# Attention values: mixing by V per tile instead of mixing inputs and then applying the V weights

### What does this kernel compute?

```python
# x: (8, 512, 128); one sequence per core. All float32.
xn = layernorm(x)
s  = causal_attention(xn) @ out_w.T + out_b           # one head, 128 wide, 512 keys
y  = xn
for i in range(6):                                     # six layers
    u = shift_tokens(y)                                # half of the features moved by one token
    q, k, v = split(u @ Wqkv[i], 3)                    # 16 heads of 64 each
    q, k = l2norm(q) * qs, l2norm(k) * ks              # then rotary embedding with scales
    attn = softmax(8 * q @ k2.T + mask)                # windows of 32 tokens, keys: own and last window
    y = (attn @ v2) @ Wo[i] + y
    u = shift_tokens(y)
    a, gate = split(layernorm(u) * g + b @ W1[i] + b1, 2)   # inner width 341
    y = (a * gelu(gate)) @ W2[i] + b2 + y
out = x + s * silu(y)
```

### Which lines change?

Q, K and V are now all projected per tile: `values_in` makes V in two halves of 512 columns, ScalarE copies it to `v_sb`, DMAs spread it over windows in `v2` (7 transfers per tile and 6 for a layer's first, of 64 or 128 KB, against 10 and 8 of 32 or 64 KB), and `values` multiplies V of each head and window by the fp32 probabilities: 64 products of 64 rows by 64 columns with 32 moving columns, which go to four quarters of the array in turn. The row transposes, `mix`, the copies of `mixed`, and the low part of the probabilities are gone. The V weights are split into high and low parts with those of Q and K, in pieces of 768 columns where there were 512; output and FFN weights are loaded from step 2 of a layer on, in 8 pieces. The second half of K is turned by VectorE from PSUM; GpSimd turns only Q's second half. The order of the work on every engine, and the banks of the ring, are laid out anew.

```diff
-WVO = HD + PAIRS * C
-WVO_PIECES, WF_PIECES = 8, 4
+WO = PAIRS * C
+WQKV = 3 * HD
+WCOLS = WQKV // 4
+WO_PIECES, WF_PIECES = 4, 4
...
-LATE = NT - 1
+LATE = NT - 2
...
+            def duplicate_values(n, r):
+
+                if not valid(n):
+                    return
+                sp.wait_ge(v_ready.sem, v_ready.of(n, r + 1))
+                if n:
+                    sp.wait_ge(valued.sem, valued.of(n - 1, 2))
                 else:
...
+                to, cols = D * r, slice(512 * r, 512 * r + 512)
+                this, last = v_sb[:, n % 2, cols], v_sb[:, (n - 1) % 2, cols]
+                done = s_v2[r]
+                if n % NT:
+                    sp.dma_start(flat(v2[to:to + W, 0]), last[P - W:P]).then_inc(done, 16)
+                sp.dma_start(flat(v2[to + W:to + 2 * W, 0]), this[0:W]).then_inc(done, 16)
+                for w in range(1, WPT):
+                    if w != 2 * r + 1:
+                        sp.dma_start(flat(v2[to:to + 2 * W, w]), this[W * (w - 1):W * (w + 1)]).then_inc(done, 16)
+
...
-                if (s + 1) // NT + 1 < DEPTH and c % 2 == 0:
-                    load_split((s + 1) // NT + 1, (s + 1) % NT, c // 2)
+                if (s + 1) // NT + 1 < DEPTH and c < 3:
+                    load_split((s + 1) // NT + 1, (s + 1) % NT, c)
                 if c == 1 and s % NT == 0 and layer + 1 < DEPTH:
                     load_rotary(layer + 1)
-                if s < 2:
-                    for k in range(3 * c, 3 * c + 3) if s == 0 else ():
-                        load_output(0, k) if k < WVO_PIECES else load_ffn(0, k - WVO_PIECES)
-                elif s >= LATE:
-                    layer, k = (s - LATE) // NT + 1, (s - LATE) % NT * 4 + c
-                    if layer < DEPTH and k < WVO_PIECES:
+                if s == 0:
+                    for k in range(2 * c, 2 * c + 2):
+                        load_output(0, k) if k < WO_PIECES else load_ffn(0, k - WO_PIECES)
+                elif s >= LATE and c % 2 and (s - LATE) // NT + 1 < DEPTH:
+                    layer, k = (s - LATE) // NT + 1, (s - LATE) % NT * 2 + c // 2
+                    if k < WO_PIECES:
                         load_output(layer, k)
-                    elif layer < DEPTH and k < WVO_PIECES + WF_PIECES:
-                        load_ffn(layer, k - WVO_PIECES)
+                    else:
+                        load_ffn(layer, k - WO_PIECES)
                 if s == NT and c == 3:
...
-                turned_product(nc.gpsimd, n, g, 512, raw[:, g, :]).then_inc(turned.sem, 1)
+                    pool.wait_ge(joined.sem, joined.of(n - 1, RAW + 1))
+                turned_product(nc.gpsimd, n, RAW, 512, raw[:]).then_inc(turned.sem, 1)
...
-                turn(s + 3, 1)
-                next_weights_low(s + 3)
-                join(s + 3, 1)
-                normalise(s + 3)
-                probabilities(s + 2)
-                turn(s + 4, 0)
-                next_rotary(s + 3)
-                deviations(s + 1)
-                join(s + 4, 0)
+                join(s - 5, 1)
+                normalise(s - 5)
+                next_rotary(s - 2)
+                turn(s - 4)
+                deviations(s - 7)
+                probabilities(s - 6)
+                join(s - 4, 0)
+                next_weights_low(s - 5)
...
+            def values_copy(n, j):
+                if not valid(n):
+                    return
+                job = ("V", n, j)
                 if n >= 2:
...
+                    act.wait_ge(s_v2[j], 16 * v2_dmas(n - 1))
+                    act.wait_ge(valued.sem, valued.of(n - 2, 2))
+                evacuate(job, v_sb[:, n % 2, 512 * j:512 * j + 512], bank_of(job)[:], v_ready)
...
-                if c % 2 == 0:
+                if c == 2 * RAW + 1:
+                    dve.wait_ge(raw_ready.sem, raw_ready.of(n, 1))
+                else:
                     dve.wait_ge(squared.sem, squared.of(n, c + 1))
-                else:
-                    dve.wait_ge(raw_ready.sem, raw_ready.of(n, g + 1))
                 tab = rot[:, n // NT % 2, :, n % NT, g, :]
                 bank, heads = pj[c % 2], H // 2
                 last = nc.vector.tensor_tensor(t1[:, n % 2, g, h:h + 512].rearrange("p (h d) -> p h d", h=heads),
                                                bank[:].rearrange("p (h d) -> p h d", h=heads),
                                                tab[:, 0].unsqueeze(1).to_broadcast([P, heads, D]), ALU.mult)
-                if c % 2 == 0:
-                    last = turned_product(nc.vector, n, g, 0, bank[:])
+                if c != 2 * RAW + 1:
+                    last = turned_product(nc.vector, n, g, h, bank[:])
                 last.then_inc(roped.sem, 1)
...
+                variances(s - 3)
+                rope(s, 2)
+                standardise(s - 3)
+                affine(s - 3)
+                rope(s, 3)
+                maxima(s - 1)
+                sums_of_squares(s)
+                gated_values(s - 3, 0)
+                gated_values(s - 3, 1)
+                gated_values(s - 3, 2)
+                scale(s - 1)
+                norms(s, 0)
+                norms(s, 1)
+                norms(s, 2)
+                causal_add(s - 1)
+                layer_output(s - 3)
+                norms(s, 3)
+                norms(s, 4)
+                norms(s, 5)
+                input_low(s + 1)
+                norms(s, 6)
+                norms(s, 7)
+                norms(s, 8)
+                residual(s - 2)
+                causal_max(s + 1)
+                causal_bias(s + 1)
+                sums(s - 1)
+                centre(s - 2)
+                rope(s + 1, 0)
+                causal_reciprocal(s + 1)
+                causal_normalise(s + 1)
...
+            def values_in(n, j):
+                if not valid(n):
+                    return
+
+                if n % NT == 0:
+                    pe.wait_ge(w_lo_ready.sem, w_lo_ready.of(n // NT, WCH))
...
+                bank, cols = job("V", n, j), slice(2 * HD + 512 * j, 2 * HD + 512 * j + 512)
+                hi, lo = w_hi[:, n // NT % 2, cols], w_lo[:, n // NT % 2, cols]
+                mm(bank[:], xs_hi[:, n % NT], hi, True, False)
+                mm(bank[:], xs_hi[:, n % NT], lo, False, False)
+                mm(bank[:], xs_lo[:, n % NT], hi, False, True).then_inc(ring_filled, 1)
+
+            def values(n, i):
+
+                if not valid(n):
+                    return
+
+                pe.wait_ge(pT_ready.sem, pT_ready.of(n, i // 2 + 1))
...
+                for r in range(2):
+                    pe.wait_ge(s_v2[r], 16 * v2_dmas(n))
...
+                banks = [job("U", n, r) if i == 0 else bank_of(("U", n, r)) for r in range(2)]
...
+                for w in range(WPT):
+                    for f in range(2):
+                        for r in range(2):
+                            c, q = 2 * i + f, P * i + W * w
+                            rows, cols = slice(D * r, D * r + D), slice(512 * r + D * c, 512 * r + D * c + D)
+                            own = v_sb[rows, n % 2, cols] if w == 2 * r + 1 else v2[rows, w, c, :]
+                            last[r] = mm(banks[r][D * f:D * f + D, q:q + W], own, pT[rows, c, W * w:W * w + W])
+                if i == 3:
+                    for r in range(2):
+                        last[r].then_inc(valued.sem, 1)
...
+                attend(s - 4, 1)
+                causal_scores(s - 1)
+                transpose_qk(s - 2, 0, 1)
+                causal_mix(s - 2)
+                project(s - 1, 0)
+                project(s - 1, 1)
+                mean(s - 4)
+                values_in(s - 3, 1)
+                transpose_qk(s - 2, 1, 0)
+                variance(s - 4)
+                transpose_qk(s - 2, 1, 1)
                 project(s - 1, 2)
-                mean(s - 4)
+                causal_project(s)
+                project(s - 1, 3)
+                causal_transpose(s - 1)
+                scores_open(s - 2)
+                scores(s - 2, 0)
+                spread(s - 4)
+                scores(s - 2, 1)
+                values_in(s - 2, 0)
+                scores(s - 2, 2)
                 transpose_p(s - 3, 0)
-                scores_open(s - 2)
+                scores(s - 2, 3)
                 transpose_p(s - 3, 1)
-                variance(s - 4)
-                scores(s - 2, 0)
-                project(s - 1, 3)
-                causal_mix(s - 2)
-                scores(s - 2, 1)
-                spread(s - 4)
-                scores(s - 2, 2)
-                mix(s - 3, 0)
-                mix(s - 3, 2)
-                scores(s - 2, 3)
                 hidden(s - 4, "GATE")
-                causal_transpose(s - 1)
                 hidden(s - 4, "VALUE")
                 values(s - 3, 0)
                 shift(s - 2)
                 values(s - 3, 1)
+                values(s - 3, 2)
+                values(s - 3, 3)
+                transpose_qk(s - 1, 0, 0)
+                causal_out(s - 2)
```

(138 more changed lines are left out.)

179 lines of the change are left out of this document (45 added, 134 removed).

### What did one profiled run look like?

One profiled execution on the slowest core, in us unless ns is written; L12 is line 12 of the kernel. 1 busy time (PEld: TensorE's weight loads), 2 busy tenths in 40 slices (PEclk: granted clock), 3 DMA queues, 4 the chain that ended last, 5 costly groups with the idle time before them and its releaser, 6 DMA issues.

```text
span 491.3 us, 16669 instructions; the slowest of 8 cores (484.4 to 491.3 us)
## 1 busy us (share of the span) xinstructions
PE 445.1 (91%) x6454; PEld 371.3 (76%) x6454; DVE 408.5 (83%) x859; ACT 382.1 (78%) x728; POOL 325.5 (66%) x228
## 2 busy tenths in 40 slices
PE   3446999999999999999999999999999999999773
PEld 3234778888788888888878877888888888888663
DVE  2487799999999999999999999899999888875433
ACT  2334678889888889888988987988898798888544
POOL 4667876886886786687688678669767756750100
PEclk9997799999999999999999999999999999999986
DMA  7540212523131341132232123132112310110100
GB/s 136 141 127 13 62 39 76 125 62 82 43 85 51 94 110 40 31 104 61 73 100 60 33 77 109 29 87 58 49 59 72 80 35 17 45 29 22 40 1 21
DMA packets 35212, 31.74 MB, mean 65 GB/s; under 512 B 5952, under 2 KB 34624, under 8 KB 35136
## 3 DMA queue, kind: packets, MB, share of 16 engines
q1 hardware_dynamic: 35136, 30.69, 23.9%
HBM read 18.21 MB, written 0.26 MB: 38 GB/s over the span
## 4 chain that ended last, share of the span: by engine, by line
PE 70%; DVE 17%; issue 4%; ACT 4%; DMA 2%; POOL 1%; SPq 1%; DVEq 0%; ACTq 0%; POOLq 0%
PE ring L1095 28%; PE pj L1095 16%; PE sc L1095 11%; PE ring L1131 8%; DVE norm_v L826 7%; PE ring L1182 4%; DVE mx L862 3%; DVE norm_v L836 3%; DMA wst<-wqk_dram 2%; PE ring L1261 1%; PE ring L1192 1%; DVE ring L928 1%; DVE norm_p L783 1%; SPq L369 1%; ACT mixed L567 1%
## 5 line engine op out<-in xcount | busy, mean ns | idle before, releaser
L472 POOL TENSOR_TENSOR t<-t 128x1024 f32<-128x1024 f32 x48 | 113.8, 2371 | 48.1 <-DVE t L812 48.0
L553 ACT ACTIVATE sq<-pj 128x512 f32<-128x512 f32 x96 | 57.4, 598 | 34.1 <-PE pj L1095 32.0
L812 DVE TENSOR_TENSOR t<-pj,rot 128x512 f32<-128x512 f32 x96 | 66.1, 688 | 14.1 <-ACT sq L553 8.4
L491 POOL TENSOR_TENSOR t<-t,norm_r 128x1024 f32<-128x1024 f32 x24 | 45.7, 1905 | 46.0 <-DVE norm_r L792 40.9
L317 POOL TENSOR_TENSOR t<-raw,rot 128x512 f32<-128x512 f32 x48 | 61.6, 1284 | 7.0 <-ACT raw L562 7.0
L567 ACT ACTIVATE mixed<-ring 128x512 f32<-128x512 f32 x96 | 49.6, 603 | 18.1 <-PE ring L1095 18.1
L1095 PE MATMUL pj<-w_hi,xs_hi 128*128 128x512 f32 x96 | 46.7, 487 | 12.7 <-DVE xs_lo L966 11.7
L826 DVE TENSOR_REDUCE norm_v<-sq 128x32 f32<-128x2048 f32 x24 | 54.6, 2276 | 0.7 <-ACT sq L553 0.6
L1131 PE MATMUL ring<-eye,t 128*128 128x128 f32 x384 | 53.1, 284 | 1.9 <-POOL t L472 1.3
L1095 PE MATMUL ring<-mixed,wvo_sb 128*64 128x128 f32 x768 | 52.5, 279 | 1.6 <-ACT mixed L567 1.0
L501 POOL TENSOR_TENSOR pn<-e,den 128x1024 f32<-128x1024 f32 x24 | 45.7, 1906 | 11.9 <-DVE den L893 11.9
(11 more groups left out here) (124 smaller groups left out, 1057.8 us busy)
## 6 DMA issues: line engine op xcount, KB each, us to landing
x<-rows SPq DMA_DIRECT2D x144, 64.0 KB, 2.0
wst<-wqk_dram SPq DMA_DIRECT2D x48, 128.0 KB, 2.9
wvo_sb<-wvo_dram SPq DMA_DIRECT2D x48, 128.0 KB, 3.4
x<-rows SPq DMA_DIRECT2D x84, 32.0 KB, 1.8
wf_sb<-wf_dram SPq DMA_DIRECT2D x18, 134.5 KB, 3.2
wf_sb<-wf_dram SPq DMA_DIRECT2D x6, 134.0 KB, 3.2
qsc_sb<-qsc_dram SPq DMA_DIRECT2D x6, 128.0 KB, 5.4
tab_sb<-tabs_dram SPq DMA_DIRECT2D x1, 512.0 KB, 7.4
```

Of the source, the lines that this page charges most:

```text
L472: nc.gpsimd.tensor_tensor(v, v, t2[:, g, :], ALU.add).then_inc(joined.sem, 1)
L491: nc.gpsimd.tensor_tensor(v, v, norm_r[:, n % NORMS, H:2 * H].unsqueeze(2).to_broadcast([P, H, D]), ALU.mult).then_inc(normed.sem, 1)
L553: nc.scalar.activation(sq[:, c // 2, h:h + 512], pj[c % 2][:], ACT.Square).then_inc(squared.sem, 1)
L812: last = nc.vector.tensor_tensor(t1[:, n % 2, g, h:h + 512].rearrange("p (h d) -> p h d", h=heads), bank[:].rearrange("p (h d) -> p h d", ...
```

### What were the times without the change?

| | before |
|---|---|
| median of 3 runs | 493.35 us (491.76 to 493.73) |
| the profiled execution's own time | 493.12 us |
| its span, slowest core | 491.3 us (cores: 484.4 to 491.3 us) |
| granted TensorE clock, all cores | 0.971 to 0.987 |
| TensorE busy | 445.1 us, 91% |
| VectorE busy | 408.5 us, 83% |
| ScalarE busy | 382.1 us, 78% |
| GpSimd busy | 325.5 us, 66% |
| DMA | 31.74 MB, mean 65 GB/s |

### What was predicted before the run?

The prediction took TensorE as the bound, VectorE nearly as full; of TensorE's 29 us less (136 - 63 - 44), 18 us over 24 tiles should arrive, giving 475 us, range 461 to 489 us.

### Faster or slower?

About level: a run takes 0.5% more time than it did.

The changed kernel takes 495.69 us (median of 20 runs, 492.01 to 535.15), the kernel before beside it 492.50 us (490.91 to 495.18): a ratio of 1.005 with an interval of 1.0032 to 1.0069, so half a per cent slower. 475 us and a gain were forecast. The ratio leaves out disturbed executions, such as the one of 535 us. The execution in the profile after took 492.69 us, 3 us less than the median, so its pauses are rather at the low end.

The account below looks back on a forecast made before the run.

Parts of the forecast that it names:

- TensorE loses 136 us and gains 107, so 29 us less: TensorE: `values` by weights, `mix` and row transposes go (136 us); V adds 63 us, 1,536 small products 44; 1.2 us less per tile.
- The small products cost 29 ns each with four places of the array at work: TensorE's small products in `values`: twice the 14.4 ns of a score product with eight places, so 44 us.
- The fear that the small products would not overlap and cost 105 us: TensorE's small products at 68 ns each, 32 us more work, about 515 us; slower by over 0.5% had chance 0.08.
- In steady state both engines are nearly full, TensorE a little more: Mid-run tiles of 17.4 us in the kernel before: TensorE busy 445 us of 491, VectorE 408.5.
- VectorE's 14 us help: VectorE loses 30.7 us of low parts, gains 16 us of turned products; busy about 394 us, TensorE about 416.
- The period falls by 0.8 us, to 16.6, which is 18 us over 24 tiles: Time per tile: not all of TensorE's 29 us arrives, since VectorE becomes nearly as tight; 18 us less in all.
- The transfers of V are covered: DMAs of V move 1.5 times the rows' bytes; several us between V and its use should cover them.

### Why was the prediction wrong?

**The main cause.** TensorE's load hardly fell, and its small products came so densely that it paused for instructions. Undisturbed tiles went only from 17.4 to 17.0 us, about 10 us over the run, and pauses took that back: they came to 9.4 to 13.5 us on a core, where the kernel before had 0.4 to 3.6. All of them end where one block of 256 TensorE instructions passes into the next, after the fetch of that block (16 KB) has landed. With the 64 small products of a tile replaced by 10 large ones of the same total time (2.15 us against 2.13), and waits and transfers untouched, the pauses fell to 0 to 0.8 us, and the kernel took 476.6 us where the changed one took 495.7: 19 us hang on the many small instructions.

- *TensorE loses 136 us and gains 107, so 29 us less.* This step failed, by its way of measuring. It added the busy times of groups whose products overlap. From start to start in the timeline, `mix` (the probabilities times the shifted rows) took 1.66 us per tile, the product with the V weights 2.06 and the row transposes 0.22, 95 us over 24 tiles and not 136; making V takes 1.69 us per tile, 41 us and not 63; the small products 2.13, 51 us and not 44. The balance is 3 us, not 29. The Trainium skill, Perfetto Trace Analysis, "Summary: the profiler window per engine type", says that a TensorE record begins when the reading of its operands begins, and that its end is an estimate. The trace fits: records of 0.29 us start 0.12 us apart.
- *The small products cost 29 ns each with four places of the array at work.* Near: 33 ns. But this was luck of two errors. The 14.4 ns per score product, taken from 3,072 records, were the price of half a product, since each leaves two records; from start to start a score product over eight places takes 24 ns. And half as many places did not cost twice that, 48 ns, but 33. The fear that the small products would not overlap and cost 105 us, with 515 us in all, did not come true; it too was priced per record, and its 32 us more would have given 525 us.
- *In steady state both engines are nearly full, TensorE a little more.* Half right. The tile before was a ring through 12.3 us of TensorE and 5.1 us of VectorE (standardising, sums of squares, norms, maxima), and `mix` stood beside VectorE's part. With eight of the 24 products of `mix` per tile left out in the kernel before, it took 493.6 us against 494.6, no measurable gain; with these eight made twice, 500.1. So part of what TensorE lost had cost no time before.
- *VectorE's 14 us help.* They, and 21 more, were saved (408.5 to 373.6 us busy). 16 of the 21 are one small operation on the norms, which took 0.94 us before and 0.17 after. Before, it ran beside GpSimd's low part of the weights and ended some 0.04 us after it, 20 times out of 24; the new order keeps them apart. So some 0.75 us of VectorE's 5.1 was this delay; moving GpSimd's operation alone was not tried. The new order took VectorE's stretch out of the ring, and the next bound lay at 16.9 us: ScalarE's copy of the probabilities, two table loads of 1.28 us, the GELUs and the copy of the values, some 5 us, and TensorE's way round. With half of the small products left out the tiles still took 16.9 us (477.8 us in all), TensorE waiting 24 times for ScalarE.
- *The period falls by 0.8 us, to 16.6, which is 18 us over 24 tiles.* It fell by 0.4, and not on all tiles, and ScalarE would have stopped it at 16.9. (24 times 0.8 is 19.2.) Two of four tiles took 17.6 to 18.3 us. The 69 pauses within runs of small products, on eight cores, all end 1.2 to 1.7 us after a fetch of 16 KB of instructions landed, and those on the six cores whose records are complete all stand at the ends of blocks. They recur every four tiles, since a layer has 2,816 TensorE records, 11 blocks of 256. The forecast had no term for instructions.
- *The transfers of V are covered.* Nearly: without them the kernel took 489.8 us, 6 us less than with them, and the pauses stayed at 7.6 to 10.9 us. They are not late; some of the 6 us may be fetches that meet less traffic.

The Trainium skill, Runtime: NRT & Kernel Launch, "Instruction fetch mechanics", says that instructions come in blocks of 16 KiB, 256 at a time, through a DMA queue of the sequencer, and that crossing a block is mostly hidden. The sizes agree (67 fetches, 1.10 MB, 17,153 records). That it is hidden holds for most blocks, and not for those that end in a long run of small products: from the start of a fetch to the next product 2.2 to 3.0 us pass in the 69 pauses, and the 64 small products of a tile, with 128 records and as many weight loads, a whole block, pass in 2.1 us.

What stays open: between the first and the last tile the large products save 11 to 17 us on a core by the traces, of which pauses over 0.42 us explain 9 to 13; shorter ones and the second tile, which took 17.5 to 20.7 us after and 16.2 with large products, hold the rest, not told apart. Neither adding instructions that cost TensorE no other time nor moving the ends of blocks was tried, so density is shown through fewer or larger products only.

### What carries over to other kernels?

Price a piece of TensorE's work by the distance from its first start to the next piece's start in the timeline, never by adding busy times of groups that overlap, and look whether it stands on the path or beside another engine's part of it. Ask of a change that puts many small products in a row how many instructions TensorE then takes per microsecond, and look for pauses without a wait and for the instruction queue beside them; counting TensorE's records from the start tells whether the pauses stand at the ends of blocks of 256. When the bounding engine is relieved, look for the next ring: here three (VectorE's at 17.4 us, TensorE's at 17.0, ScalarE's at 16.9) lay within 0.5 us.

### What did the runs show of the hardware?

- TensorE paused 0.5 to 2.2 us in the midst of runs of 64 by 64 fp32 products with 32 moving columns, and went on 1.2 to 1.7 us after a 16 KB instruction fetch had landed. The pauses stood 187 to 189 records past a multiple of 256 in the stream of its products, weight loads and semaphore instructions. With V's transfers left out (19.75 MB moved in place of 37.87) they came to 7.6 to 10.9 us on a core in place of 9.4 to 13.5.
- The end of a block alone cost nothing visible: in runs of 32 small products in place of 64, 12 ends of blocks on core 0 passed without a pause over 0.42 us.
- 64 such products over four places took 2.13 us, 33 ns each; 64 score products of 64 by 32 with 64 moving columns over eight places took 1.54 us, 24 ns each.
- Four groups of small products, each between products of another shape, took 0.60 us each; three in a row took 1.53.
- An operation of VectorE on 128 by 32 elements took 0.18 us alone and 0.9 to 1.3 us where it ran beside GpSimd's operation that makes the weights' low part; it then ended some 0.04 us after that one.
